# Edge weights inside the column one-hots, subtractions off GpSimd, one barrier per block change, degrees summed on VectorE

### What does this kernel compute?

```python
xn = layernorm(x)                                    # 1250 x 1024, padded to 1280 = 10 tiles of 128
x  = x + gnn(xn, edges) + linear_attention(xn)       # both added to x
x  = x + moe(layernorm(x))                           # 8 experts, top 4, and a shared one

def gnn(x, edges, W, b):                             # 20,000 edges and one self loop per node
    h = x @ W.T + b
    deg = zeros(n).at[row].add(1.0)
    norm = deg[row] ** -0.5 * deg[col] ** -0.5
    return segment_sum(norm[:, None] * h[col], row)

def linear_attention(x):                             # 16 heads of 64
    q, k, v = x @ Wq.T, x @ Wk.T, x @ Wv.T
    kv = einsum('bshd,bshe->bhde', k, v)
    return (einsum('bshd,bhde->bshe', q, kv) / 8) @ Wo.T
```

### Which lines change?

The column one-hots carry each edge's weight (1 or 4096), so that a row is a compare with one scalar that holds either the edge's folded source plus one or zero. They are made in rounds 2 to 6 of `project_kv` and no longer in rounds 4 to 7. The subtractions for W_o, W_q and W that were GpSimd's go to VectorE. Constants of the counts' stage are made in `project_kv`; GpSimd clears `kv_hi` and `kv_lo`, and VectorE begins the stage with the rows of block 0. The semaphores of a block are cleared by GpSimd inside the next one, so a block change has one meeting of the engines. Each degree tile is reduced on VectorE to 128 x 128, split in two parts, and summed by two matmuls in place of ten.

```diff
 class Phase(ExitStack):
     def __exit__(self, *error):
-        self.opened.__exit__(*error)
+        if self.opened is not None:
+            self.opened.__exit__(*error)
         if error[0] is None:
-            self.clear()
+            for s in self.scr["stale"]:
+                self.nc.release_semaphore(s)
+            self.scr["stale"] = self.sems
-    def clear(self):
-        with self.nc.Block() as block:
-            @block.gpsimd
-            def _(pool):
-                for s in self.sems:
-                    pool.sem_clear(s)
...
+def clear_stale(pool, scr):
+    for s in scr["stale"]:
+        pool.sem_clear(s)
...
+COLUMNS = {2: ((23, 55),), 3: ((55, 71),), 4: ((71, 107),), 5: ((107, 143),), 6: ((0, 23), (143, NCH))}
...
             def edge_places():
-                link(nc.vector.tensor_scalar(e_place[:, :], e_dst[:, :], 0.0, None, ALU.max))
+                nc.vector.tensor_scalar(e_fold[:, :], e_src[:, :], 1.0, None, ALU.add)
+                link(nc.vector.tensor_scalar(e_weight[:, :], e_src[:, :], float(FOLD), None, ALU.is_ge))
+                nc.vector.scalar_tensor_tensor(e_fold[:, :], e_weight[:, :], -float(FOLD), e_fold[:, :], ALU.mult, ALU.add)
+                nc.vector.tensor_scalar(e_weight[:, :], e_weight[:, :], STEP - 1.0, 1.0, ALU.mult, ALU.add)
+                link(nc.vector.tensor_scalar(e_place[:, :], e_dst[:, :], 0.0, 1.0, ALU.max, ALU.add))
...
             def columns(a, z):
                 for c in range(a, z):
-                    i = nc.vector.tensor_scalar(col[:, c // 2, c % 2, :], e_lanes[:, :], e_place[:, c:c + 1], None, ALU.is_equal)
+                    i = nc.vector.tensor_scalar(col[:, c // 2, c % 2, :], nodes[:, 0:T], e_place[:, c:c + 1], e_weight[:, c:c + 1], ALU.is_equal, ALU.mult)
...
-                if m >= 4:
-                    columns((m - 4) * NCH // 4, (m - 3) * NCH // 4)
+                for a, z in COLUMNS.get(m, ()):
+                    columns(a, z)
...
 # mixing_and_adjacency, GpSimd
-            nc.gpsimd.iota(nodes_i, pattern=[[1, FOLD]], base=0, channel_multiplier=0).then_inc(lane_set, 1)
-            nc.gpsimd.iota(own_i[:, :], pattern=[[T, NT // 2]], base=0, channel_multiplier=1).then_inc(lane_set, 1)
-            for j in range(1, C, 2):
-                low(wo_raw[:, j, :], j % WB, o_hi_done, j + 1, o_lo_done[1])
-            for c in range(2, C):
-                low(w_raw[:, c % 2, :], c % 2, q_hi_done, c + 1, q_lo_more)
-            for c in range(C):
-                pool.wait_ge(g_hi_done, c + 1)
-                nc.gpsimd.tensor_tensor(scr["matrix_lo"][:, c, :], wg_raw[:, c, :], scr["matrix_hi"][:, c, :].bitcast(F32), ALU.subtract).then_inc(g_lo_done, 1)
+            nc.gpsimd.memset(kv_hi[:, :].bitcast(F32), 0.0).then_inc(kv_zero, 1)
+            nc.gpsimd.memset(kv_lo[:, :].bitcast(F32), 0.0).then_inc(kv_zero, 1)
+            clear_stale(pool, scr)
...
 # mixing_and_adjacency, VectorE
-            nc.vector.memset(kv_hi[:, :].bitcast(F32), 0.0).then_inc(kv_zero, 1)
-            nc.vector.memset(kv_lo[:, :].bitcast(F32), 0.0).then_inc(kv_zero, 1)
...
             def wo_low(j):
-                if j % 2 == 0 and j < C:
-                    low(wo_raw[:, j, :], j % WB, o_hi_done, j + 1, o_lo_done[0])
+                if j < C:
+                    low(wo_raw[:, j, :], j % WB, o_hi_done, j + 1, o_lo_done)
...
-                    link(nc.vector.scalar_tensor_tensor(masked[:, :], dst[:, :], float(n * T), weight[:, :], ALU.is_ge, ALU.mult))
+                    link(nc.vector.scalar_tensor_tensor(masked[:, :], dst[:, :], float(n * T), src[:, :], ALU.is_ge, ALU.mult))
...
-                            i = nc.vector.tensor_scalar(pick(row, at, j), nodes[:, :], src2[:, bass.ds(p, 1), j], masked2[:, bass.ds(p, 1), j], ALU.is_equal, ALU.mult)
+                            i = nc.vector.tensor_scalar(pick(row, at, j), nodes[:, :], masked2[:, bass.ds(p, 1), j], None, ALU.is_equal)
...
                 block_rows(0)
+                kv_low()
...
                 for n in range(2, C - 1):
                     block_rows(n)
+                    if n == 2:
+                        wq_low(n)
                     decode(n)
+                    wq_low(n + 1)
                 block_rows(C - 1)
                 block_rows(C)
                 decode(C - 1)
+                for c in range(C // 2):
+                    wg_low(c)
                 block_rows(C + 1)
                 decode(C)
+                for c in range(C // 2, C):
+                    wg_low(c)
                 decode(C + 1)
...
 # features_and_aggregate, VectorE
             def tile(t, b):
+                dve.wait_ge(deg_in, 16 * t + 16)
+                nc.vector.tensor_reduce(deg_part[:, :], by_node(deg_at), AX, ALU.add)
...
+                nc.vector.tensor_tensor(deg_sum[:, :], deg_part[:, :], deg_low[:, :], ALU.add).then_inc(sum_done, 1)
+                dve.wait_ge(sum_hi_done, t + 1)
+                nc.vector.tensor_tensor(sum_lo[:, :], deg_sum[:, :], sum_hi[:, :].bitcast(F32), ALU.subtract).then_inc(sum_lo_done, 1)
...
 # features_and_aggregate, TensorE
             def degree(t):
                 pe.wait_ge(deg_ready, t + 1)
-                pe.wait_ge(deg_in, 16 * t + 16)
-                pe.matmul(pdeg[:, :], deg_at[:, 0:T], ones[:, :], start=True, stop=False)
...
-                for j in range(1, NT):
-                    m = pe.matmul(pdeg[:, :], deg_at[:, j * T:(j + 1) * T], ones[:, :], start=False, stop=j == NT - 1)
-                m.then_inc(deg_mm, 1)
+                pe.wait_ge(sum_lo_done, t + 1)
+                pe.matmul(pdeg[:, :], sum_lo[:, :], ones[:, :], start=True, stop=False)
+                pe.matmul(pdeg[:, :], sum_hi[:, :], ones[:, :], start=False, stop=True).then_inc(deg_mm, 1)
```

More of the change, by code:

```diff
@@ L28, with __init__ @@
 class Phase(ExitStack):
-    def __init__(self, nc):
+    def __init__(self, nc, scr):
         super().__init__()
-        self.nc, self.sems = nc, []
+        self.nc, self.sems, self.scr, self.opened = nc, [], scr, None
     def sem(self, name):
@@ L147 @@
 FOLDED = ((0, 256), (256, 640))
+COLUMNS = {2: ((23, 55),), 3: ((55, 71),), 4: ((71, 107),), 5: ((107, 143),), 6: ((0, 23), (143, NCH))}
 def project_kv(nc, io, scr):
-    with Phase(nc) as ctx:
+    with Phase(nc, scr) as ctx:
         sb = lambda n, s, d: ctx.enter_context(nc.sbuf_tensor(n, s, d))
@@ L171, in project_kv @@
         kvT, ident = scr["kvT"], scr["ident"]
-        e_src, e_dst, e_place, bounds = scr["e_src"], scr["e_dst"], sb("p1_place", [EC, NCH], F32), scr["bounds"]
-        e_lanes = sb("p1_lanes", [EC, T], F16)
+        e_src, e_dst, e_place, bounds = scr["e_src"], scr["e_dst"], at("p1_place", [EC, NCH], F32, g_hi), scr["bounds"]
+        e_weight = at("p1_weight", [EC, NCH], F32, g_lo)
+        e_fold, nodes = scr["e_fold"], scr["nodes"]
         src_i, dst_i = at("p1_src_i", [EC, NCH], I32, col), at("p1_dst_i", [EC, NCH], I32, col, 640)
-        lanes_i, up_i = at("p1_lanes_i", [EC, T], I32, col, 1280), at("p1_up_i", [1, NPAIR], I32, col, 1792)
+        up_i = at("p1_up_i", [1, NPAIR], I32, col, 1792)
         up, down = at("p1_up", [1, NPAIR], F32, col, 2112), at("p1_down", [1, NPAIR], F32, col, 2432)
@@ L180, in project_kv @@
         e_ones = at("p1_e_ones", [EC, 1], BF16, col, 3008)
+        own_i, nodes_i = at("p1_own_i", [T, NT // 2], I32, col, 3072), at("p1_nodes_i", [T, FOLD], I32, col, 3136)
         at_least, inside = at("p1_at_least", [EC, NT + 1, NCH], BF16, x_lo), at("p1_inside", [EC, NT, NCH], BF16, x_lo, 3488)
@@ L238, in _ @@
                 nc.gpsimd.tensor_tensor(x_lo[:, t, :], x[:, t, :], x_hi[:, t, :].bitcast(F32), ALU.subtract).then_inc(x_lo_done, 1)
-            nc.gpsimd.iota(lanes_i[:, :], pattern=[[1, T]], base=0, channel_multiplier=0).then_inc(iotas, 1)
             nc.gpsimd.iota(up_i[:, :], pattern=[[1, NPAIR]], base=1, channel_multiplier=0).then_inc(iotas, 1)
+            nc.gpsimd.iota(nodes_i[:, :], pattern=[[1, FOLD]], base=1, channel_multiplier=0).then_inc(iotas, 1)
+            nc.gpsimd.iota(own_i[:, :], pattern=[[T, NT // 2]], base=1, channel_multiplier=1).then_inc(iotas, 1)
             for m in range(C):
@@ L396, in edge_blocks @@
                 dve.wait_ge(edges_in, 32)
-                dve.wait_ge(iotas, 2)
+                dve.wait_ge(iotas, 3)
                 dve.wait_ge(gram_mm, C)
@@ L400, in edge_blocks @@
                 nc.vector.memset(e_ones[:, :], 1.0)
-                nc.vector.tensor_copy(e_lanes[:, :], lanes_i[:, :])
                 nc.vector.tensor_copy(up[:, :], up_i[:, :])
+                nc.vector.tensor_copy(nodes[:, :], nodes_i[:, :])
+                nc.vector.tensor_copy(scr["own"][:, :], own_i[:, :])
+                nc.vector.tensor_copy(scr["eye"][:, :], ident[0:T, 0:T])
                 link(nc.vector.tensor_copy(e_dst[:, :], dst_i[:, :]))
@@ L566, in mixing_and_adjacency @@
         kv_zero, kv_hi_done, kv_lo_done = sem("p2_kv_zero"), sem("p2_kv_hi_done"), sem("p2_kv_lo_done")
```

(126 more changed lines are left out.)

2 lines of the change are left out of this document (removed).

### What did one profiled run look like?

The page is one execution under the profiler, slowest core; times in us unless marked ns, Lnnn a source line. Parts: engine busy times, 40 slices in busy tenths (PEclk is TensorE's granted clock), DMA queues, the critical chain, the costliest instruction groups (busy, mean ns, idle before and its releaser), DMA issues. The chain is left out here.

```text
span 1741.4 us, 23342 instructions
## 1 busy us (share of the span) xinstructions
PE 1601.4 (92%) x7648; PEld 1299.3 (75%) x7649; DVE 734.6 (42%) x1521; ACT 453.9 (26%) x868; POOL 268.1 (15%) x456
## 2 busy tenths in 40 slices
PE   6999948897699999999996999999999999999996
PEld 5878826664488787887774788888888888888884
DVE  8455865446333221654465324242333333242521
ACT  3331114122011200233334214241323232241411
POOL 3211102114000000000000122222121212222221
PEclk9999969998799999999998999999999999999998
DMA  7401131324243755523243426253444535253222
GB/s 286 177 25 40 34 121 59 99 79 184 74 158 133 277 184 168 190 97 110 97 153 114 169 60 191 64 165 99 110 134 104 160 86 174 60 173 80 51 52 60
DMA packets 77902, 211.05 MB, mean 121 GB/s; under 512 B 7032, under 2 KB 30328, under 8 KB 77840
## 3 DMA queue, kind: packets, MB, share of 16 engines
q1 hardware_dynamic: 63696, 160.88, 25.8%
q0 software_dynamic: 14144, 49.36, 12.6%
HBM read 152.76 MB, written 59.51 MB: 122 GB/s over the span
## 5 line engine op out<-in xcount | busy, mean ns | idle before, releaser
L2017 DVE TENSOR_TENSOR p_a<-p_sg,p_u 128x512 f32<-128x512 f32 x43 | 29.6, 687 | 342.5 <-PE p_u L117 342.5
L115 PE MATMUL p_y<-p_d_hi,p_aT_lo 128*128 128x512 f32 x364 | 147.3, 405 | 1.9 <-DVE p_aT_lo L2027 1.4
L115 PE MATMUL p_g<-p_gu_hi,p_xT_lo 128*128 128x512 f32 x344 | 140.5, 408 | 5.4 <-DVE p_gu_lo L2001 3.5
L117 PE MATMUL p_y<-p_d_hi,p_aT_hi 128*128 128x512 f32 x364 | 142.7, 392 | 0.0
L116 PE MATMUL p_y<-p_d_lo,p_aT_hi 128*128 128x512 f32 x364 | 142.3, 391 | 0.0
L117 PE MATMUL p_g<-p_gu_hi,p_xT_hi 128*128 128x512 f32 x344 | 135.2, 393 | 0.0
L116 PE MATMUL p_g<-p_gu_lo,p_xT_hi 128*128 128x512 f32 x344 | 134.7, 392 | 0.0
L117 PE MATMUL p_u<-p_gu_hi,p_xT_hi 128*128 128x512 f32 x344 | 134.0, 389 | 0.0
L115 PE MATMUL p_u<-p_gu_hi,p_xT_lo 128*128 128x512 f32 x344 | 133.9, 389 | 0.0
L116 PE MATMUL p_u<-p_gu_lo,p_xT_hi 128*128 128x512 f32 x344 | 133.9, 389 | 0.0
L79 POOL TENSOR_TENSOR spare<-spare 1x1 f32<-1x1 f32 x213 | 39.0, 183 | 560.9 <-DMA out_x<-p_y,p_to 218.7
(11 more groups left out here) (350 smaller groups left out, 3497.5 us busy)
## 6 DMA issues: line engine op xcount, KB each, us to landing
gu_raw<-in_gate_up SPq DMA_DIRECT2D x64, 512.0 KB, 6.2
d_raw<-in_down SPq DMA_DIRECT2D x32, 512.0 KB, 6.6
p_x<-in_x SPq DMA_DIRECT2D x20, 512.0 KB, 5.1
xT_hi_ring<-xT_hi SPq DMA_DIRECT2D x20, 512.0 KB, 4.7
xT_lo_ring<-xT_lo SPq DMA_DIRECT2D x20, 512.0 KB, 5.6
AT_hi<-p_hi SPq DMA_DIRECT2D x10, 640.0 KB, 3.7
p_deg_at<-AT_hi SPq DMA_DIRECT2D x10, 640.0 KB, 4.0
p_at_hi<-AT_hi SPq DMA_DIRECT2D x10, 640.0 KB, 4.6
```

The source lines that it names most:

```text
L115: pe.matmul(out, lhs_lo, rhs_hi, start=start, stop=False)
L117: return pe.matmul(out, lhs_hi, rhs_hi, start=False, stop=stop)
L2017: nc.vector.tensor_tensor(a[:, :], sg[:, :], pu[:, :], ALU.mult).then_inc(a_done, 1)
```

### What were the times without the change?

| | before |
|---|---|
| median of three runs | 1739.46 us (1737.73 to 1744.86) |
| profiled execution, its span | 1743.19 us, 1741.4 us |
| TensorE busy | 1601.4 us (92%) |
| VectorE busy | 734.6 us (42%) |
| ScalarE busy | 453.9 us (26%) |
| GpSimd busy | 268.1 us (15%) |
| granted clock of TensorE, mean | 0.967 |

### What happened to the run time?

New time over old: 0.9758, so faster.

| | before | after |
|---|---|---|
| median | 1739.03 us (4 runs) | 1698.47 us (4 runs, 1695.97 to 1700.0) |
| ratio, 95% interval | | 0.9758 (0.9735 to 0.978) |
| profiled execution, span | 1743.19, 1741.4 us | 1695.97, 1694.2 us |
| TensorE, VectorE, GpSimd busy | 1601.4, 734.6, 268.1 us | 1585.9, 761.7, 228.9 us |

The medians lie 40.6 us apart.

What follows compares the result with a forecast made beforehand. TensorE, busy 92% of the span, was taken as the bound, idle at the counts' ends and block changes. 9.5 + 9.5 + 2.5 + 4 + 4 + 8 = 37.5 us off 1739.5, less 1 to 2: 1703 us, 1688 to 1722.

Steps and rivals of the forecast that it cites:

- The tail: End of the counts' stage: VectorE's rows, 18 in 22.57 us while GpSimd subtracts, get faster without it; gain 9 to 10 us.
- The degrees: Degree tiles: nine small matmuls go per tile, about 0.8 us each tile, so 8 us over ten; VectorE's reduction runs under features.
- The head: Before the first count: earlier columns, set-up in the stage before and clearing on GpSimd gain 9 to 10 us.
- The later block changes: Changes after the counts: the first loses the clearing and one barrier, about 4 us; two later ones give about 2 each.
- The clock: Start of the features: 2 to 3 us more gained where they no longer start at the low clock.
- rounds where VectorE now holds TensorE up: A deduction from the summed gains: 1 to 2 us lost in rounds where TensorE waits for VectorE.
- The forecast's other ending: Whole kernel: VectorE becomes the bound through subtractions, second scalars and reductions; about 1755 us, slower given 0.02.

### Why was the prediction right in its sum, and where its terms were off?

The kernel became 40.6 us faster (1739.0 to 1698.5, ratio 0.9758, 0.9735 to 0.978), and 1703 us had been forecast between 1688 and 1722. The main cause is that TensorE, busy over nine tenths of the span, lost idle time and small work at four kinds of places. Put back one at a time, the parts cost 16.0 us (semaphores cleared in a block of their own at each block change), 9.7 (W's subtractions on GpSimd), 8.8 (degrees by ten matmuls) and 5.0 (columns made late): 39.5 of the 40.6. That the sum fits so closely is luck. The 95% intervals of these ratios are some 3 us to either side; the columns that were put back are 2.4 us dearer than those of the kernel before; and two more parts, put back alone, moved the time by 0.9 us (clears and low part of kv in front) and 2.9 (rows with a second scalar), neither clear of the noise. What the runs show is the size of each of the three large parts, and that together with the columns they make up most of the gain.

- The tail: 9 to 10 us had been forecast, from rows that VectorE made in 1.25 us each beside GpSimd's subtractions. With those subtractions alone put back the kernel took 1708.1 us, 9.7 more, and TensorE waited 13.3 us for rows in place of 4.3. This step held in mechanism and size, but the mean hid how it works: of the 18 rows that the forecast read as made beside GpSimd, only eight were, one to each subtraction, at 2.31 to 2.47 us; the other ten took 0.43. That VectorE's own four subtractions hide under the block before held too: they end at 419.2 us, and TensorE is on that block until 421.7. The Trainium skill, page "SBUF — State Buffer", section "Who interferes with whom", says that GpSimd shares VectorE's second pair of memory ports, that a VectorE instruction in a two-port mode and a GpSimd instruction block each other for a whole instruction, and that a `tensor_scalar` can enter such a mode. The trace agrees with a block for a whole instruction: with the subtractions back on GpSimd, a row beside one took up to 2.484 us and a subtraction 19.26 / 8 = 2.41, and a row behind the last one 0.37. That the rows run in a two-port mode is not shown by a run.
- The degrees: 8 us had been forecast from the small matmuls, 8.8 were measured with them put back, 0.90 a tile in the trace. VectorE's new work runs under the features, as said.
- The head: 9 to 10 us had been forecast, 10.6 stand in the trace at the first count. But the forecast took the columns, the clearing and the set-up as one serial chain that counts in full. That step failed for the set-up: with the clears and the low part of kv put back in front, the first count came 4.6 us later, and the end of the counts only 2.7, the time 0.9, because the same work, moved behind block 0, had made block 1 wait 2.9 us. Put back alone, the clearing moved the first count by 4.4 us and the columns by 4.4, of which about 2 are left at the price that columns had before (6.58 us for forty, against 9.00). With the 4.6 of the set-up that makes some 11 us, the 10.6 of the head.
- The later block changes: 4 us had been given to the first and about 2 to each of two more. They gave 4.1, 2.2 and 4.9, and with the clearing put back alone 3.8, 2.6 and 4.7 came back. The term that was mis-sized is the last one: it was estimated from another change, where TensorE's own wait before it, 9.9 us, could have been read; it fell to 4.9.
- The clock: 2 to 3 us had been given for features that no longer start at the low level. This step failed. After 6.3 us of idleness TensorE still starts the features at half its clock: its matmuls take 0.63 us until 441.5, where before they took 0.63 until 469.2; 3.6 us against 5.7, so about 1 us was saved. The clock gave something at a place that the forecast did not name: the first products of the mix start at the upper level after 1.59 us of idleness, where they started at the lower one after 3.84, and again at the lower one with the clearing put back, after 4.18; 1.4 us.
- One or two us had been taken off for rounds where VectorE now holds TensorE up. The products with W_o, where its subtractions are now, take 20.6 us (248.4 to 269.0) against 19.5: 1.1 lost. No run puts the subtractions for W_o and W_q back alone.
- The forecast's other ending, VectorE as the bound at about 1755 us, did not come: VectorE's busy time rose by 27 us, and TensorE's waits for rows fell from 14.8 us to 4.3.

The misses did not cancel. The later changes (3 us more than forecast), the head and the degrees (1 more each) and the clock at the features (1.5 less) leave some 4 us by the traces, and the forecast of 1703 us came out 4.5 too high.

### What carries over to other kernels?

A GpSimd instruction beside VectorE can cost more than the work that it takes over: here each of eight subtractions of 2.4 us on GpSimd held up one row of VectorE for its whole length (2.5 us in place of 0.44), and on VectorE four of the same took 4.62 us, 1.16 each. A mean over a merged group hides this: 18 rows at 1.25 us were eight at 2.4 and ten at 0.43. Put bookkeeping such as semaphore clearing inside the next block, on an engine that is idle there; it was the largest single part. And when work is moved out of a serial head, look at what waits for it next: the worth is what the end of the stage gains, not its start.

### What did the runs show of the hardware beyond that?

- Clearing a block's semaphores with a meeting of its own costs 2.6 to 4.7 us of TensorE's time at each of four changes: with it put back alone, the waits there grew by 4.4, 3.8, 2.6 and 4.7 us.
- A second per-partition scalar costs VectorE 0.06 us an instruction: 0.444 against 0.384 on 640 elements, and 9.00 / 40 = 0.225 against 6.58 / 40 = 0.165 on 128.
- The reduction of 1280 elements per partition to 128, in groups of ten that are read with a stride of 128 elements, takes 2.46 us, as the changed kernel's timeline shows:

```profile
455.87 2.46 DVE L1145 TENSOR_REDUCE p_deg_part<-p_deg_at 128x128 f32<-128x1280 f32 x1
```

The Trainium skill, page "VectorE: DVE Perf Modes", section "The perf-mode tier table (the rule you actually need)", lists a reduction in the 1x mode for every input. At one element per cycle of the 0.96 GHz that the page gives for VectorE, the estimate would be 1280 / 0.96 ns = 1.33 us; the trace does not agree, and the measured 2.46 us decides. Whether the stride or the short groups of ten cause the difference is not shown. It cost nothing here, since it lies under 11 us of features.
